# Attention, a recurrent scan and a mixture of experts on one core: the work between two batches goes beside the scores, most input gates go into block 0 of the scan

## What was changed

The interpolation, keys, values and queries of batch b+1 and the output product of batch b-1 become one sequence of matmuls (`beside_scores`), of which a fixed number (`QUOTA`) is issued after each score group of batch b. It writes the two banks 6 and 7 in turn, each claimed when its last content has been read. VectorE and ScalarE read these results; VectorE does so ahead of the maximum of a later group (`READY`). Keys, queries and values are held twice. Of the input gates the attention computes those of the first 64 positions alone (`first_gates`): three batches beside the scores of the last, the last batch's at the end; they stay in SBUF. The gates of blocks 1 to 7 are computed in the scan's block 0 (`later_gates`), in place of the matmuls on zeros; block 1's stay in SBUF, the rest goes through DRAM.

```diff
-WARM = 8
+GIS = 4
...
+        wih = keep("wih", [P, 2, M3, KT, P], F16)
         bias = keep("bias", [P, 2, M3], F32)
-        gi_dram = nc.dram_tensor("gi_scratch", (NBLK, P, M3, B, TB), F32, kind="Internal").ap()
+        spare = keep("spare", [P, 8 * S], F32)
+        h = keep("h", [P, KT, B], F32)
...
+        UM, KM, OM = KT * 4, KT * 2, QT
+        QUOTA = ([0] * 10 + [7, 8, 9, 10] + [7, 8, 9, 10] * 4 + [11, 11], [4, 6, 7, 9] * 8, [4, 6, 7, 9] * 8, [7, 8, 9, 8] + [0] * 4 + [7, 8, 8, 9] * 6)
+
+        def sizes(b):
+            out = [("o", n, OM) for n in range(KT)] if b >= 1 else []
+            if b + 1 < B:
+                out += [("u", n, UM) for n in range(KT)] + [("k", n, KM) for n in range(2)] + [("v", n, 2 * KM) for n in range(2)]
+                out += [("q", n, KM) for n in range(QT)]
+            return out
+
+        def ready_at(b):
+            at = {}
+            matmuls, g = 0, 0
+            for kind, n, size in sizes(b):
+                matmuls += size
+                while g < NG and sum(QUOTA[b][0:g + 1]) < matmuls:
+                    g += 1
+                at[kind, n] = g + 1
+            return at
+
+        READY = [ready_at(b) for b in range(B)]
...
+                    if b + 1 < B:
+                        if n < KT:
+                            hat_part(b + 1, n)
+                        elif n == KT:
+                            hat_end(b + 1)
+                        elif n == KT + 1:
+                            hat_high(b + 1)
+                        elif n == KT + 2:
+                            x_high(b + 1)
+
+            def gi_part(first, last):
+                for m in range(M3):
+                    at = m + (0 if first == 0 else M3)
+                    act.wait_ge(g_done, at + 1)
+                    nc.scalar.activation(gi0[:, m, first:last], ps[:, 6 + m % 2, 0:(last - first) * TB].rearrange("p (b t) -> p b t", t=TB),
+                                         ACT.Identity, bias=bias[:, 0, m:m + 1]).then_inc(gi_done, 1)
...
-            x2_high(B - 1)
-            for m in range(M3):
-                gi_part(B - 1, m)
+            act.wait_ge(x2_done, B * KT)
+            nc.scalar.copy(x2s[:, 0, :, B - 1], x2T[:, :, B - 1, 0:TB]).then_inc(x2s_hi, 1)
+            gi_part(B - 1, B)
...
+            def own_part(b, kind, n):
+                if kind == "o":
+                    x2(b - 1, n)
+                elif kind == "u":
+                    u_low(b + 1, n)
+                elif kind == "k":
+                    k_low(b + 1, n)
+                elif kind == "q":
+                    q_split(b + 1, n)
...
+                    if half == 0:
+                        for kind, n, _ in sizes(b):
+                            if READY[b][kind, n] == g:
+                                own_part(b, kind, n)
...
+            def claim(freed, count):
+                j = claimed[0] % 2
+                claimed[0] += 1
+                if j in held:
+                    pe.wait_ge(*held[j])
+                held[j] = (freed, count)
+                return ps[:, 6 + j, :]
...
+            def first_gates(first, last):
+                pe.wait_ge(x2s_lo, KT if first == 0 else KT + 1)
+                pe.wait_ge(x2s_hi, 1 if first == 0 else 2)
+                pe.wait_ge(wih_hi, 3)
+                pe.wait_ge(wih_lo, 3)
                 for m in range(M3):
-                    if m >= 2:
-                        pe.wait_ge(gi_done, b * M3 + m - 1)
+                    out = claim(gi_done, m + 1 + (0 if first == 0 else M3))
                     for k in range(KT):
                         for w in range(2):
                             for x in range(2):
-                                mm = pe.matmul(ps[:, 6 + m % 2, :], wih[:, w, m, k], pair2[:, x, k],
+                                mm = pe.matmul(out[:, 0:(last - first) * TB], wih[:, w, m, k], x2s[:, x, k, first:last].rearrange("p b t -> p (b t)"),
                                                start=(k + w + x == 0), stop=(k == KT - 1 and w + x == 2), skip_group_check=True)
                                 if k == KT - 1 and w + x == 2:
                                     mm.then_inc(g_done, 1)
                                 yield
 
-            def scores(b, g, gates):
+            def beside_scores(b):
+                if b == 0:
+                    pe.wait_ge(cs_ready, 1)
+                else:
+                    yield from out_product(b - 1)
+                if b + 1 < B:
+                    yield from interpolate(b + 1)
+                    yield from keys_values_queries(b + 1)
+                else:
+                    yield from first_gates(0, B - 1)
...
-                for _ in range((3, 5, 7, 9)[st]):
-                    next(gates, None)
...
+                beside = beside_scores(b)
+                need(pe, exp_done, b * NP)
                 for g in range(NG):
-                    scores(b, g, gates)
-                for _ in gates:
+                    scores(b, g)
+                    for _ in range(QUOTA[b][g]):
+                        next(beside, None)
+                for _ in beside:
                     pass
-                need(pe, gi_done, b * M3)
+                bank_free()
...
-                if b + 1 < B:
-                    interpolate(b + 1)
-                out_product(b)
-            for _ in input_gates(B - 1):
+            for _ in out_product(B - 1):
                 pass
-
-
-def scan_and_ffn(nc, a, ps, x2T, whh, bias, gi_dram):
+            for _ in first_gates(B - 1, B):
+                pass
...
+        gi = (spare[:, 0:M3 * B * TB].rearrange("p (m b t) -> p m b t", m=M3, b=B), gi1[:])
+        xs = sb("xs", [P, 2, 2, KT, B, TB], F16)
+        gis = sb("gis", [P, GIS, B, TB], F32)
...
+        AHEAD = 2
+        GATES = (NBLK - 1) * M3
+        G_UNITS = 2 * KT
+
+        def g_begun(i):
+            return max(0, -(-GATES * G_UNITS * (i - AHEAD + 1) // (TB - AHEAD)))
+
+        G_AT = [next(i for i in range(TB) if g_begun(i) >= G_UNITS * (j + 1)) for j in range(GATES)]
+        g_at = [[j for j in range(GATES) if G_AT[j] == i] for i in range(TB)]
+        XS_AT = {(q, k): k // 2 if q == 0 else G_AT[M3 * (q - 1)] + 1 + 2 * k for q in range(NBLK - 1) for k in range(KT)}
+        xs_at = [[(q, k) for q in range(NBLK - 1) for k in range(KT) if XS_AT[q, k] == i] for i in range(TB)]
...
+            def send_gates(j):
+                sp.wait_ge(g_out, j + 1)
+                sp.dma_start(gi_dram[1 + j // M3, :, j % M3], gis[:, j % GIS].rearrange("p b t -> p (b t)")).then_inc(gi_sent[j % GIS], 16)
+
+            def gi_load(blk, m):
+                sp.wait_ge(h_ready, (blk - 1) * TB + 1)
+                sp.dma_start(gi[blk % 2][:, m].rearrange("p b t -> p (b t)"), gi_dram[blk, :, m]).then_inc(gi_in[blk % 2], 16)
...
+            def inputs_low(q, k):
+                pool.wait_ge(xs_hi, q * KT + k + 1)
+                nc.gpsimd.tensor_tensor(xs[:, q % 2, 1, k], x2T[:, k, :, (q + 1) * TB:(q + 2) * TB], xs[:, q % 2, 0, k],
+                                        ALU.subtract).then_inc(xs_lo, 1)
...
+            def gates_out(j):
+                act.wait_ge(g_done, j + 1)
+                m = j % M3
+                if j < M3:
+                    out = gi1[:, m]
+                else:
+                    need(act, gi_sent[j % GIS], (j - M3) // GIS * 16)
+                    out = gis[:, j % GIS]
+                nc.scalar.activation(out, ps[:, YB + j % 2, 0:TOK].rearrange("p (b t) -> p b t", b=B), ACT.Identity,
+                                     bias=bias[:, 0, m:m + 1]).then_inc(g_out, 1)
...
-            def warm():
-                for _ in range(WARM):
-                    pe.matmul(ps[:, WB, :], zero[:, 0:P], zero[:], start=True, stop=True, skip_group_check=True)
+            def later_gates():
+                for j in range(GATES):
+                    q, m = divmod(j, M3)
+                    need(pe, g_out, j - 1)
+                    for k in range(KT):
+                        pe.wait_ge(xs_lo, q * KT + k + 1)
+                        for w in range(2):
+                            for x in range(2):
+                                mm = pe.matmul(ps[:, YB + j % 2, 0:TOK], wih[:, w, m, k], xs[:, q % 2, x, k].rearrange("p b t -> p (b t)"),
+                                               start=(k + w + x == 0), stop=(k == KT - 1 and w + x == 2), skip_group_check=True)
+                            if k == KT - 1 and w == 1:
+                                mm.then_inc(g_done, 1)
+                            yield
...
+                if f == 0:
+                    pe.wait_ge(init_in, 4 * 16)
+                    pe.wait_ge(gw_ready, 1)
+                    pe.wait_ge(dwT_zero, 1)
+                    pe.wait_ge(g_out, GATES)
...
-                        warm()
+                        take(gates, g_begun(i) - (g_begun(i - 1) if i else 0))
```

(153 more changed lines are left out.)

255 lines of the change are left out of this document (115 added, 140 removed).

## What the kernel has to compute

```python
def cell(h, x):
    gi = x @ W_ih + b_ih
    gh = h @ W_hh + b_hh
    i_r, i_z, i_n = jnp.split(gi, 3, axis=-1)
    h_r, h_z, h_n = jnp.split(gh, 3, axis=-1)
    r = jax.nn.sigmoid(i_r + h_r)
    z = jax.nn.sigmoid(i_z + h_z)
    n = jnp.tanh(i_n + r * h_n)
    h_new = (1.0 - z) * n + z * h
...
x = x + attention(interpolate(x, cond_2048), wq, wk, wv, wo)
x = x + ffn(scan(cell, cond_2048, x), gate_w, w1, w2, w3, sw1, sw2, sw3)
```

## Baseline

| | |
|---|---|
| time, median of 3 runs | 2842.96 us (2837.81 to 2844.52) |
| the profiled execution's own time | 2845.31 us |
| its span | 2843.5 us |
| TensorE busy | 2648.8 us (93%), 69058 matmuls |
| VectorE busy | 1974.1 us (69%) |
| ScalarE busy | 1039.1 us (37%) |
| GpSimd busy | 1165.2 us (41%) |
| DMA | 215.62 MB, mean 76 GB/s |

### Its profile

The page is one execution under the profiler, slowest core; times in us unless marked ns, Lnnn a source line. Parts: engine busy times, 40 slices in busy tenths (PEclk is TensorE's granted clock), DMA queues, the critical chain, the costliest instruction groups (busy, mean ns, idle before and its releaser), DMA issues.

```text
span 2843.5 us, 158391 instructions
## 1 busy us (share of the span) xinstructions
PE 2648.8 (93%) x69058; PEld 1965.4 (69%) x69058; DVE 1974.1 (69%) x7087; ACT 1039.1 (37%) x3509; POOL 1165.2 (41%) x2955
## 2 busy tenths in 40 slices
PE   5589898997799999999999999999999999999999
PEld 2234343443355578888888888888888888888888
DVE  3766757575166687777778777787877877777722
ACT  3363625435122233333333333333333333333333
POOL 0532212203122245545545554454545455455444
PEclk9599999999899999999999999999999999999999
DMA  3201001020500023223323332322332232233254
GB/s 145 96 2 32 20 19 29 5 43 9 112 4 4 4 82 110 87 86 112 89 82 95 105 90 86 108 89 82 95 110 88 89 108 87 78 99 89 82 147 134
DMA packets 186198, 215.62 MB, mean 76 GB/s; under 512 B 76448, under 2 KB 127904, under 8 KB 184224
## 3 DMA queue, kind: packets, MB, share of 16 engines
q1 hardware_dynamic: 184352, 201.29, 23.9%
q10 hardware_dynamic: 1152, 4.19, 0.4%
HBM read 188.65 MB, written 16.78 MB: 72 GB/s over the span
## 4 chain that ended last, share of the span: by engine, by line
PE 62%; DVE 6%; issue 2%; POOL 1%; ACT 1%; DMA 1%; DVEq 0%; SPq 0%; POOLq 0%; ACTq 0%
PE ps L1051 26%; PE ps L1076 23%; PE ps L1091 11%; PE ps L1065 2%; DVE turn_n L931 1%; DVE turn L934 1%; DVE npre L937 1%; DVE fresh L944 1%; ACT cand L846 1%; DVE hcur L949 1%; DVE hcur L946 1%; POOL hidf L774 1%; DMA w<-in_w 1%; DMA gi<-gi_scratch 0%; DVE h L947 0%
## 5 line engine op out<-in xcount | busy, mean ns | idle before, releaser
L1051 PE MATMUL ps<-whh,hcur 128*32 128x128 f16 x49152 | 793.2, 220 | 59.8 <-DVE hcur L949 28.9
L1051 PEld LDWEIGHTS ps<-whh,hcur 128*32 128x32 f16 x49152 | 697.2, 97 | 200.1 <-DVE hcur L949 163.0
L1076 PE MATMUL ps<-hb,w 128*128 128x256 f16 x6400 | 784.9, 274 | 2.9 <-issue 2.0
L1076 PEld LDWEIGHTS ps<-hb,w 128*128 128x128 bf16 x6400 | 604.3, 98 | 98.0 <-DMA w<-in_w 1.4
L766 POOL COPY hb<-hcur 128x32 f16<-128x32 f16 x512 | 169.8, 332 | 665.3 <-DVE hcur L949 665.3
L839 ACT ACTIVATE r<-ur 128x16 f32<-128x16 f32 x512 | 110.6, 216 | 888.2 <-DVE ur L925 888.2
L1091 PE MATMUL ps<-hid,w 128*128 128x256 f16 x3200 | 428.4, 273 | 2.5 <-POOL hid L786 1.8
L1091 PEld LDWEIGHTS ps<-hid,w 128*128 128x128 bf16 x3200 | 312.4, 98 | 42.5 <-issue 5.2
L774 POOL TENSOR_TENSOR hidf<-up 128x256 f32<-128x256 f32 x400 | 291.7, 729 | 98.9 <-POOL hid L786 51.4
L786 POOL TENSOR_TENSOR hid<-hidf,hid 128x256 f16<-128x256 f32 x400 | 269.0, 673 | 62.4 <-ACT hid L835 62.4
L922 DVE STREAM_TRANSPOSE turn<-ps 128x128 f32<-128x128 f32 x512 | 161.7, 316 | 171.5 <-PE ps L1051 161.8
(11 more groups left out here) (137 smaller groups left out, 3288.3 us busy)
## 6 DMA issues: line engine op xcount, KB each, us to landing
w<-in_w SPq DMA_DIRECT2D x400, 256.0 KB, 2.7
w<-in_w SPq DMA_DIRECT2D x400, 128.0 KB, 2.7
gi_scratch<-stage SPq DMA_DIRECT2D x48, 256.0 KB, 2.6
gi<-gi_scratch SPq DMA_DIRECT2D x7, 1536.0 KB, 8.2
x2T<-in_xT SPq DMA_DIRECT2D x4, 1024.0 KB, 7.4
out<-xo ACTq DMA_DIRECT2D x8, 512.0 KB, 4.5
stage<-in_W_hh SPq DMA_DIRECT2D x1, 3072.0 KB, 11.0
x2T<-in_W_ih SPq DMA_DIRECT2D x1, 3072.0 KB, 11.7
```

The source lines that it names most:

```text
L1051: mm = pe.matmul(ps[j * COLS:(j + 1) * COLS, bank, 0:P], hcur[:, k], whh[:, s, k, at:at + P], start=(k + s == 0), stop=(k == KT - 1 and s ...
L1076: mm = pe.matmul(ps[:, UB[u], w * TOK:(w + 1) * TOK], w13[:, u, w, k], hb[:, f % 2, s, k].rearrange("p b t -> p (b t)"), start=(w + k + s ...
```

## A guess before measuring

It took TensorE running almost alone between attention batches and the step's chain in the scan's block 0 as the bounds. Sum: 2843 - 90 (overlap) - 45 (end of attention) + 20 (block 0) = 2728 us, range 2690 to 2775.

## On the chip

The edit saved 3.6% of the run time.

The changed kernel took 2737.31 us (median of 4 runs, 2735.66 to 2739.84), the kernel before 2841.02 us beside it (4 runs): ratio 0.9636, 95% interval 0.9621 to 0.9652. The profiled spans are 2737.9 and 2843.5 us.

What follows compares the result with a forecast made beforehand.

Steps and rivals of the forecast that it cites:

- 90 us forecast for the overlap: Attention, score stages: 41 us off the serial path three times, less four stages' growth of 8 us, about 90 us saved.
- 41 us of TensorE work between two batches: Attention: interpolation, output product, keys, values and queries run almost alone on TensorE from 193.7 to about 234 us.
- 8 us by which each of four score stages would grow: Attention: each score stage expected to grow by 6 to 12 us, batch 0's by about as much; 4 x 8 in the sum.
- 18 reads: Score stages, VectorE: 50 us of maxima per batch get 18 evictions, bounded by 0.82 us each, 15 us at most.
- the way by which the change could make the kernel slower: VectorE's in-order waits at evictions: score stages grow 35 us each, block 0 goes to 290 us, 2870 total; slower 0.03.
- The end of the attention: 45 us predicted: Last output product to scan: 64 columns per gate remain, no DRAM trip; about 45 us saved.
- about 20 us in place of 69: From the last output product (694.8 us) to the scan's start near 764: about 20 us expected instead of 69.
- Block 0: 20 us predicted: Scan's block 0: carries 1344 gate matmuls of 256 columns and takes 20 us more than before.
- 255 were forecast: Scan's block 0: about 255 us by the measure of 244 us a block, against 235 before.
- the rate that the forecast names: Scan: 256 us held 7775 matmuls of 7406 per block, so 244 us a block.

## Review

### Why the prediction was right

The forecast was 2728 us, range 2690 to 2775; the kernel took 2737.31. The direction and the mechanism were right, one term of the sum was much too large, and another was missing. That the two nearly cancelled is luck.

**Main cause: interpolation, keys, values, queries and output product run beside the maxima instead of between the batches.** With all of this work issued behind the last score group, and everything else of the change kept, the kernel took 2845.17 us (one run), as long as before the change; its scan began at 760.5 us instead of 652.0. The score stage is not bound by TensorE's amount of work: the maxima alone took 61 us, of which VectorE was busy for 46.7 and TensorE for 30.8, and with 41 us of TensorE work beside them, the old input gates, 64, so that TensorE's time there is nearly free. Its work there hardly grew (963 matmuls in batch 1's stage before, 952 after). The move of the gates into the scan made the room on TensorE (62.2 of the 64 us were busy there before); in the score stage that room by itself was worth about 3 us. Of the 105.6 us between the two profiles, 55.8 were saved up to the last batch's negated maxima (the negation ends a score stage), where the overlap acts, and 51.8 between there and the scan's second step, where the smaller last gates act too: without the overlap 27 us of that second part were left.

**The term that was too large: 90 us forecast for the overlap, 55.8 measured.** The forecast took 41 us of TensorE work between two batches as saved three times, less 8 us by which each of four score stages would grow. First, not all of the 41 us stood alone before: the interpolation began at 193.7 us while the previous batch's normalising on VectorE ran to 199.3, so about 35 were exposed, 17 us less over three batches. Second, the score stages grew by 12.2, 13, 12 and 0.5 us, 38 instead of 32. Third, 8 us were lost in the passes from the negated maxima to the end of the normalising, 5.2 of them because the negation itself took 2.39 and 3.63 us in batches 0 and 1 instead of 0.43. The start was 3 us later.

**Why the score stages grew.** The prediction named 18 reads that VectorE has to do between the maxima, at most 15 us, and had its waits, in order, as the way by which the change could make the kernel slower. Both are there, the waits far smaller than that. VectorE's busy time went from 50.5 to 60.6 us in a stage. The rest were waits that start at TensorE: it takes its work in order, the output product stood after the first score group and waited 8.13 us for its input, and VectorE, out of scores, idled for 5.03 us. With the same work begun after the third group the stages went from 77 to 70.5 us with VectorE as busy as before, and the kernel took 2712.63 us. A further reordering, interpolation ahead of the output product, gave nothing more (2711.96 us). What is left, 70.5 against 64 us, goes with VectorE's 10 us of added work; that this is all of it was not tried by taking the work away.

TensorE's granted clock was 0.92 and 0.91 in the two stages with these waits, 1.00 before: after the idle 8.13 us the first four matmuls spanned 1.89 us, and after the 2.75 us the next eight 3.58, 0.47 and 0.45 us each, where seven of the same size from 224.47 us on took 1.69, 0.24 each. That is the lower of the two levels, 1.2 against 2.4 GHz. The Trainium skill ("TensorE: Matmul & The Clock Gate", "What's actually happening") says that a gate passes half of the clock pulses when the array was idle; these two rates agree with it.

**The end of the attention: 45 us predicted, 51.8 measured** from batch 3's negated maxima to the scan's second step. The last input gates went from 43.0 to 6.3 us. GpSimd's wait for the first gates from DRAM, which before ended at 760.5 us, between the first two steps, is gone. The forecast put "about 20 us in place of 69" from the last output product to the scan; the difference of these two is 49, not 45. Between the same edges 68.4 us became 14.9, so 53.5 were saved: the term was right in kind and a little small.

**Block 0: 20 us predicted, 18.1 measured** from the second step on. A step with 22 gate matmuls takes about 3.97 us (two steps of the timeline start at 665.50 and 669.47) against about 3.63 with the matmuls on zeros. The block took 254.6 us from its first step, and 255 were forecast, but the 255 do not follow from the rate that the forecast names: 244 us for a block of 7406 matmuls give 247 for the 7488 of block 0. That the forecast hit so closely is in part luck; in steps of 3.97 us TensorE has no idle time (250.3 of 255 us busy), so that the amount of matmuls sets the pace there and no longer the step's chain.

**A term that was missing: blocks 1 to 7 are 15.8 us shorter.** The forecast left them out. Each block's input gates used to come in one transfer of 1.5 MB, issued on the same queue as the experts' weights; now twelve transfers of 128 KB are spread over the block. With the single load put back the kernel took 2748.62 us, 11.3 more, and in the window of such a load TensorE idled for 2.8 of 14 us. So most of this term is the split; blocks 1 to 7 of that run were 8.7 us longer, and the other 7 us are within what these blocks varied by between kernels that do not differ in them. In these blocks of that run TensorE waited 0.2 us in all for the transfer of weights; what it waited for at the loads of gates was not tried. The sum came out 9 us too low: 34 us too much gain for the overlap, against 7 us too little at the end of the attention, 2 us too much cost for block 0, and the 16 us of blocks 1 to 7 left out.

### What to carry to other kernels

Find the engine that sets a stage's length, and move into it what the other engines still do alone; whether the room was free or first had to be cleared, check with the moved work put back alone. An engine that takes its work in order makes every early wait everyone's wait: put work whose input arrives late behind as much ready work as the buffers allow; beginning two score groups later let the scan begin 22 us earlier here. A large load on the queue of a steady stream of weights belongs in pieces between them: six loads of 1.5 MB instead of 72 of 128 KB cost 11 us here.

### What the runs showed of the hardware that was not expected

The negation of the maxima on VectorE, f32 to f16 in SBUF, took 0.43 us when GpSimd did nothing, and 3.63 us in batch 1. GpSimd's timeline there:

```profile
287.98 4.07 POOL L209 TENSOR_TENSOR spare<-dist,spare 128x2048 f16<-128x2048 f32 x1 [61.18 <-ACT spare L260]
292.01 4.05 POOL L211 TENSOR_TENSOR spare<-x2T,spare 128x2048 f16<-128x2048 f32 x1
```

GpSimd's second instruction ends at 296.06 us, the negation at 296.34, 0.28 us later, and TensorE stood waiting for it. In batch 0 the ends are 151.67 and 151.95, the same 0.28 apart. The Trainium skill ("SBUF — State Buffer", "Who interferes with whom") states that VectorE and GpSimd share a pair of ports which one of them holds for a whole instruction, and names tensor_scalar among the operations that can need it; both ends agree with that. With the work beside the scores begun later the negation of batch 1 started at 283.68 us, took 0.61 and ended at 284.29, again 0.28 us after a GpSimd instruction (284.01). No run took GpSimd's work away. VectorE's reads of PSUM between 287 and 292 us, beside the first GpSimd instruction, kept their 0.68 us.

In the kernel before, TensorE stood idle for more than 1 us eight times in blocks 1 to 7. Six of these times began 5 to 8 us after the issue of a 1.5 MB load of gates, the other two 5 to 6 us after a store of 512 KB of results, and seven of the eight lay in the middle of a step's 96 recurrent matmuls, where the kernel has no wait. The profile has a DMA queue of kind "instruction" (q8) with 543 packets of 16 KB, about one for 254 of TensorE's 138116 matmuls and weight loads; in these blocks a packet starts every 3.9 us at the median, and in front of these eight idle times 5.2 to 8.4 us passed between two of them. In the changed kernel, with the loads split, TensorE was idle for at most 1.0 us at a time, though gaps between packets of up to 7.0 us occur there too. This looks like TensorE out of instructions behind a large transfer; it is read from the times, was not tried by itself, and is not shown.
